# The ELU stage: GpSimd adds the exponentials to the rows of x two groups ahead

### What is the reference?

```python
def _layernorm(x, axis=-1, eps=1e-05):
    m = jnp.mean(x, axis=axis, keepdims=True)
    v = jnp.var(x, axis=axis, keepdims=True)
    return (x - m) / jnp.sqrt(v + eps)
...
    x = x + _L0_ffn_ref(_layernorm(x)[None], ...)[0]      # mixture
    x = x + _L1_gnn_ref(_layernorm(x), src, dst, ...)      # attention, ends in elu(sum of messages)
    # _L1_ffn_ref: weights = _layernorm(x) @ wr; the best half of the rows gets an MLP; + _layernorm(x)
```

### What was edited?

GpSimd gets a second addition per group, `mix`, which adds the exponentials to the fetched rows of x in place, for group g+2 ahead of its old addition for group g. VectorE's two operations on a whole group become one, max(o, 0) + elu_xg. The -1 goes into the addition that ends the mixture, whose result is the x that is stored and fetched here (the layer norm between is unmoved by a constant). Quotients and exponentials run two groups ahead, where they ran one group ahead.

```diff
@@ -1258,7 +1258,7 @@
                     tt(e2t[:, q, :], e2[:, q, :], px[:, q, :], ALU.mult).then_inc(e2t_kept, 1)
                 dve.wait_ge(out_done, g + 1)
                 xg = K.x[:, ds(g * GW, GW), :]
-                own.then(dve.tensor_tensor(xg, xg, po[:, :, :], ALU.add))
+                own.then(dve.scalar_tensor_tensor(out=xg, in0=xg, scalar=-1.0, in1=po[:, :, :], op0=ALU.add, op1=ALU.add))
                 dve.sem_inc(added, 1)
                 stats_of(dve, own, K, st, xg, g * GW, GW, passed)
                 if not last(g):
@@ -1920,8 +1920,8 @@
         dots = ph.sb("dots", [P, GW])
         weights_in = ph.sem("weights_in")
         loaded, rows_out, base_out = ([ph.sem(f"{x}{i}") for i in range(2)] for x in ("loaded", "rows_out", "base_out"))
-        chain, passed, low_ready, exped, used, settled, rooted, scaled, normed, based, weighted = (
-            ph.sem(x) for x in ("chain", "passed", "low_ready", "exped", "used", "settled", "rooted", "scaled", "normed",
+        chain, passed, low_ready, exped, mixed, used, settled, rooted, scaled, normed, based, weighted = (
+            ph.sem(x) for x in ("chain", "passed", "low_ready", "exped", "mixed", "used", "settled", "rooted", "scaled", "normed",
                                 "based", "weighted"))
         block = ph.block()
 
@@ -1976,13 +1976,10 @@
                 dve.tensor_scalar(m[h][:, :, :], o[h][:, :, :], 0.0, None, ALU.min).then_inc(low_ready, 1)
 
             def rows_of(g, h):
-                dve.wait_ge(exped, g + 1)
-                own.then(dve.scalar_tensor_tensor(out=o[h][:, :, :], in0=o[h][:, :, :], scalar=0.0, in1=m[h][:, :, :],
-                                                  op0=ALU.max, op1=ALU.add))
-                dve.wait_ge(loaded[h], (g - h) * 8 + 16)
+                dve.wait_ge(mixed, g + 1)
                 dve.wait_ge(based, g + 1)
-                own.then(dve.scalar_tensor_tensor(out=xv[h][:, :, :], in0=o[h][:, :, :], scalar=-1.0,
-                                                  in1=xg[h][:, :, :], op0=ALU.add, op1=ALU.add))
+                own.then(dve.scalar_tensor_tensor(out=xv[h][:, :, :], in0=o[h][:, :, :], scalar=0.0,
+                                                  in1=xg[h][:, :, :], op0=ALU.max, op1=ALU.add))
                 dve.sem_inc(used, 1)
                 for i in range(GW):
                     own.did(dve.bn_stats(st[h][:, i, 0:6], xv[h][:, i, :]))
@@ -2010,18 +2007,21 @@
                                                   op0=ALU.mult, op1=ALU.mult))
                 dve.sem_inc(scaled, 1)
 
-            QUOTIENTS, ROWS, WEIGHTS, SCALES = 3, 2 + 2 * GW, GW + 2, 2
+            QUOTIENTS, ROWS, WEIGHTS, SCALES = 3, 1 + 2 * GW, GW + 2, 2
             PER = QUOTIENTS + ROWS + WEIGHTS + SCALES
             quotients(0, 0)
+            quotients(1, 1)
             dve.wait_ge(weights_in, 32)
 
             def body(g, h):
-                own.turn(QUOTIENTS - WEIGHTS, g, PER)
+                own.turn(2 * QUOTIENTS - WEIGHTS, g, PER)
                 if isinstance(g, int) and g == 0:
-                    own.base, own.k = QUOTIENTS, 0
+                    own.base, own.k = 2 * QUOTIENTS, 0
+                if last(g):
+                    own.base -= QUOTIENTS
                 rows_of(g, h)
-                if not last(g):
-                    quotients(g + 1, 1 - h)
+                if not far(g):
+                    quotients(g + 2, h)
                 if not (isinstance(g, int) and g == 0):
                     weights_of(g - 1, 1 - h)
                 scales(g, h)
@@ -2030,15 +2030,18 @@
 
         @block.scalar
         def _(act):
-            act.wait_ge(low_ready, 1)
-            act.activation(m[0][:, :, :], m[0][:, :, :], ACT.Exp).then_inc(exped, 1)
+            def exponentials(g, h):
+                act.wait_ge(low_ready, g + 1)
+                act.activation(m[h][:, :, :], m[h][:, :, :], ACT.Exp).then_inc(exped, 1)
+
+            for h in range(2):
+                exponentials(h, h)
 
             def body(g, h):
                 act.wait_ge(settled, g + 1)
                 act.activation(rs[h][:, :], st[h][:, :, 7], ACT.Sqrt, bias=K.eps[:, 0:1]).then_inc(rooted, 1)
-                if not last(g):
-                    act.wait_ge(low_ready, g + 2)
-                    act.activation(m[1 - h][:, :, :], m[1 - h][:, :, :], ACT.Exp).then_inc(exped, 1)
+                if not far(g):
+                    exponentials(g + 2, h)
                 act.wait_ge(scaled, g + 1)
                 act.wait_ge(rows_out[h], (g - h) * 8 + 16)
                 for i in range(GW):
@@ -2051,7 +2054,17 @@
         def _(pool):
             pool.sem_inc(based, 2)
 
+            def mix(g, h):
+                pool.wait_ge(exped, g + 1)
+                pool.wait_ge(loaded[h], (g - h) * 8 + 16)
+                pool.tensor_tensor(xg[h][:, :, :], xg[h][:, :, :], m[h][:, :, :], ALU.add).then_inc(mixed, 1)
+
+            for h in range(2):
+                mix(h, h)
+
             def body(g, h):
+                if not far(g):
+                    mix(g + 2, h)
                 pool.wait_ge(normed, g + 1)
                 pool.wait_ge(base_out[h], (g - h) * 8 + 16)
                 pool.tensor_tensor(bs[h][:, :, :], xv[h][:, :, :], xr[h][:, :, 0:D], ALU.add).then_inc(based, 1)
```

### Where does the old version spend its time?

The page is one execution under the profiler, slowest core; times in us unless marked ns, Lnnn a source line. Parts: engine busy times, 40 slices in busy tenths (PEclk is TensorE's granted clock), DMA queues, the critical chain, the costliest instruction groups (busy, mean ns, idle before and its releaser), DMA issues. The chain is left out here.

```text
span 12170.3 us, 136831 instructions
## 1 busy us (share of the span) xinstructions
PE 5738.5 (47%) x23283; PEld 4315.8 (35%) x23284; DVE 4794.1 (39%) x13971; ACT 1595.0 (13%) x3524; POOL 5054.2 (42%) x5289
## 2 busy tenths in 40 slices
PE   5633333333342222322225999555555555555139
PEld 4522222222242222222224555444444444444126
DVE  6722222222232222222224322455555555555831
ACT  1100000000000000000001333222222222222411
POOL 0155555555515555555552000344444444444231
PEclk5555555555555555555555899666666666666559
DMA  2111110111111000000000001323322332233320
GB/s 63 29 19 19 19 19 19 19 19 19 19 31 31 10 10 10 10 10 10 10 10 4 15 17 36 92 83 88 86 85 83 88 86 85 83 88 88 115 75 20
DMA packets 380969, 523.05 MB, mean 43 GB/s; under 512 B 148710, under 2 KB 278046, under 8 KB 380700
## 3 DMA queue, kind: packets, MB, share of 16 engines
q0 software_dynamic: 198928, 349.25, 11.8%
q1 hardware_dynamic: 180812, 170.51, 4.5%
q10 hardware_dynamic: 960, 0.00, 0.0%
HBM read 450.68 MB, written 68.72 MB: 43 GB/s over the span
## 5 line engine op out<-in xcount | busy, mean ns | idle before, releaser
L694 POOL DMA_INDIRECT conv_rows<-table,conv_idx x3328 | 3151.5, 947 | 2712.4 <-ACT conv_idx L682 1757.3
L747 PE MATMUL conv_pm<-conv_rows,conv_sel 128*128 x7040 | 1831.2, 416 | 4131.8 <-issue 2620.5
L747 PEld LDWEIGHTS conv_pm<-conv_rows,conv_sel 128*128 128x128 f32 x7040 | 1612.6, 324 | 4350.5 <-issue 4350.3
L1538 POOL DMA_INDIRECT att_rows<-ft_rows,att_idx x1760 | 1677.5, 953 | 3094.8 <-ACT att_idx L1552 2576.9
L736 DVE TENSOR_TENSOR acc<-acc,conv_pm 128x64 f32 (+1 forms) x3520 | 714.2, 203 | 3108.2 <-issue 2597.6
L1714 PE MATMUL att_pm<-att_rows,att_sel 128*128 128x264 f32 x3520 | 1394.4, 538 | 468.2 <-issue 340.1
L720 DVE TENSOR_SCALAR conv_sel<-iota,edges,edge_w 128x128 f32<-128x128 f32 x3528 | 1015.2, 354 | 1173.1 <-issue 1146.7
L1714 PEld LDWEIGHTS att_pm<-att_rows,att_sel 128*128 128x128 f32 x3520 | 872.7, 265 | 850.2 <-issue 641.9
L1850 DVE TENSOR_TENSOR sums<-sums,att_pm 128x264 f32 x1760 | 748.7, 425 | 213.6 <-PE att_pm L1714 160.5
L682 ACT ACTIVATE conv_idx<-sources 128x8 int32 x416 | 86.7, 208 | 5657.9 <-PE conv_pm L747 4691.9
L1793 DVE TENSOR_TENSOR_SCAN att_my<-att_fl,att_cc,att_mx 128x128 f32<-128x128 bf16 x110 | 53.2, 484 | 1383.5 <-ACT att_cc L1606 1383.5
(11 more groups left out here) (342 smaller groups left out, 6126.3 us busy)
## 6 DMA issues: line engine op xcount, KB each, us to landing
att_bc<-places SPq DMA_DIRECT2D x110, 512.0 KB
conv_rows<-table,conv_idx POOLq DMA_INDIRECT x3328
att_rows<-ft_rows,att_idx POOLq DMA_INDIRECT x1760
ft_rows<-proj_ft SPq DMA_DIRECT2D x25, 544.0 KB
x_normal<-elu_xr SPq DMA_DIRECT2D x25, 514.0 KB
x_spilled<-x_rows SPq DMA_DIRECT2D x25, 512.0 KB
elu_xg<-x_spilled SPq DMA_DIRECT2D x25, 512.0 KB
t_xg<-x SPq DMA_DIRECT2D x24, 512.0 KB
```

The costliest lines, as they stand in the source:

```text
L694: pool.indirect_dma_start(out=rows[:, k, :], out_offset=None, in_=table, in_offset=bass.IndirectOffsetOnAxis(ap=idx[:, k:k + 1], axis=0)). ...
L747: ins = nc.tensor.matmul(pm[q][:, i, :], sel[:, q * QUAD + i, :], rows[:, ds(slots[i], 1), :].rearrange("p a c -> p (a c)"), start=True, s ...
L1538: pool.indirect_dma_start(out=rows[:, k, :], out_offset=None, in_=K.ftd, in_offset=bass.IndirectOffsetOnAxis(ap=idx[:, k:k + 1], axis=0)). ...
```

### How fast was the old version?

| | |
|---|---|
| time, median of 3 runs | 12159.15 us (12153.24 to 12163.8) |
| profiled execution, its own time | 12171.98 us |
| its span in the profile | 12170.3 us |
| ELU stage, from its first quotient to the start of GpSimd's last addition | 11339.25 to 11602.0 us |
| busy in 11340 to 11604 (264 us) | VectorE 219.00, ScalarE 148.56, GpSimd 66.01, TensorE 0.00 us; DMA share 0.46 at 146 GB/s |
| mixture, 6830 to 7540 (710 us) | TensorE 702.02, VectorE 208.50 us |
| the mixture's last addition, L1261 | 25 instructions, median 1221 ns |

### What did the forecast say?

VectorE set the pace before; the prediction had a new ring of waits set the turn, +25 us, less about 6 to 8 us at the tail: +18 us, 12177 us, 8 times in 10 between 12158 and 12204.

### What happened to the run time?

About level: a run takes 0.48% more time than it did.

The changed kernel takes 12217.83 us (median of 8 runs, 12213.21 to 12227.74) against 12160.43 us of the kernel before on the same chip (8 runs, 12153.24 to 12164.85). The ratio is 1.0048, 95% interval 1.0037 to 1.0059: slower by 57 us.

What follows compares the result with a forecast made beforehand.

Steps and rivals of the forecast that it cites:

- One operation and its gap, about 1.4 us a turn, comes back: VectorE, each turn of the stage: one 1.22 us operation and its gap go, alone giving back some 35 us.
- The mixture is unmoved: The mixture: held by TensorE, its last addition keeps its size, so nothing moves there.
- GpSimd's old addition now stands behind the fetch: GpSimd's in-order queue: the old addition for g stands behind the mix of g+2, which waits for that group's fetch.
- This closes a ring of 11.5 us, with two stores back to back: Addition, store, store, fetch, landing, mix, addition: about 11.5 us a turn against 10.38, some 22 turns, +25 us.
- The last turns return some 6 to 8 us: Tail: the last two groups have no mix and run by VectorE's shorter turn, returning about 6 to 8 us.
- Slower if the additions take 2.9 us and the transfers stretch; then a turn of 12.6 us and 12202 us: GpSimd's additions at their longest, three transfers half a microsecond longer; slower by over 0.2%, chance 0.38.

### Why was the prediction wrong?

I forecast 12177 us, between 12158 and 12204, and within 0.2% of before as the likeliest; the kernel took 12217.83 us, a ratio of 1.0048. A turn is the distance between two groups in this stage, as a mean over 24: 10.38 us before, 12.70 us after.

**The main cause.** GpSimd's additions and VectorE's quotients, minimum, sums and dot products don't get through at the same time: whichever starts second is held until the first is done. Taking one addition of 1.22 us from VectorE put a second one of over 2 us on GpSimd (the mix), and that holds VectorE for longer than the operation it took away. The numbers that show it: an extra addition on GpSimd for which nobody waits, put into the kernel before, made it slower by a ratio of 1.0031, with a 0.19 us operation of VectorE stretched to 1.57 us. The exponentials added by VectorE again, with all else as changed, gave 0.9996. And the new addition cut to 8 of 256 columns and put behind GpSimd's old one, so that both were nearly out of VectorE's way, gave 0.9979 and a turn of 9.28 us. In the changed kernel VectorE's untouched operations grew by 41.6 us (minimum), 32.2 us (dot products) and 10.5 us (quotients); the operation taken away had used 30.6 us. VectorE waited for the new addition for only 2.6 us in the whole stage, so the time is in the held operations and not in a wait for the exponentials.

The Trainium skill states this rule on its page "SBUF — State Buffer", in "Who interferes with whom": VectorE in a 2-port mode, or with two SBUF inputs while GpSimd's operation reads SBUF, contends with GpSimd for one pair of ports, and the second to issue blocks fully. The traces agree: a held quotient took 3.25 us where 1.22 is its own length, and the statistics, which read one tile, took 414 ns beside the additions in the kernel before and 414 ns away from them in the changed one.

**Step by step.**

- "One operation and its gap, about 1.4 us a turn, comes back": right. VectorE's own turn is 9.0 us, and 9.28 was measured when the additions were nearly out of its way.
- "The mixture is unmoved": right, its last addition takes 1220 ns against 1221, and the changed kernel reached the ELU stage no later than the kernel before.
- "GpSimd's old addition now stands behind the fetch": right, and it matters. With the two additions swapped the turn was 11.30 us instead of 12.70, and the ratio 1.0021 instead of 1.0048.
- "This closes a ring of 11.5 us, with two stores back to back": this step failed. I priced GpSimd's additions for GpSimd's queue alone and put what they do to VectorE at nothing. The three groups of operations above grew by 84 us, nearly 4 us in each of the 22 turns between the first and the last, and these took 13.0 us each instead of 11.5. The ring exists, but it runs through VectorE: the second store waits for VectorE's dot products, and those are held by the additions, so the stores left at 11489.71 and 11492.19, 2.5 us apart. In the turn that follows, the fetch left at 11493.11 and landed after 4.5 us, the two additions took 5.4 us, the second store left 2.1 us behind them, and the next fetch 0.6 us later: 12.55 us, and 13.1 on average over 21 fetches. The missing 1.5 us of 22 turns are 33 us of the 41 us between forecast and measurement. VectorE's own work with the held time in it fills the turn as well, so the two can't be told apart in this kernel, and what the ring would take without the holding no run shows.
- "The last turns return some 6 to 8 us": wrong, and most of what is left of the 41 us. Between the starts of the last two new-x operations lay 10.0 us (11636.88 to 11646.88), against 9.7 us before (11583.78 to 11593.50). GpSimd still had the last mix and an old addition in that turn, and they held two tiny operations behind VectorE's dot products, which take 0.23 us otherwise. Timeline of the changed kernel:

```profile
11641.59 2.39 POOL L2060 TENSOR_TENSOR elu_xg<-elu_xg,elu_m 128x1024 f32<-128x1024 f32 x1 [7.45 <-DMA elu_xg<-x_spilled]
...
11641.83 2.18 DVE L1999 TENSOR_SCALAR wv<-elu_dots,elu_brt 128x4 f32<-128x4 f32 x1
11643.92 2.21 DVE L2000 TENSOR_SCALAR elu_xr<-elu_dots,elu_brt 128x4 f32<-128x4 f32 x1
11643.95 2.16 POOL L2070 TENSOR_TENSOR elu_bs<-elu_xv,elu_xr 128x1024 f32<-128x1024 f32 x1
```

- "Slower if the additions take 2.9 us and the transfers stretch; then a turn of 12.6 us and 12202 us": the nearest to what came, but for another reason. The additions took 2.85 and 2.66 us on average, because VectorE held them, and VectorE's own share of the holding was not in it.

The price was there to be read before. In the kernel before, the additions ran beside the statistics; they began while VectorE's sum in front of these was still running, and no large operation of VectorE began behind one of them, except at the very end of the stage. Timeline of the kernel before:

```profile
11601.95 2.41 POOL L2057 TENSOR_TENSOR elu_bs<-elu_xv,elu_xr 128x1024 f32<-128x1024 f32 x1 [5.20 <-ACT elu_xr L2045]
...
11602.26 2.38 DVE L1999 SCALAR_TENSOR_TENSOR elu_junk<-elu_xr,elu_wrt 128x256 f32<-128x256 f32 x1
```

A dot product with a mean of 438 ns takes 2.38 us here, beside an addition. The other direction stood in the spread of GpSimd's addition, 2407 to 2939 ns. Timeline of the kernel before:

```profile
11479.17 1.22 DVE L1984 SCALAR_TENSOR_TENSOR elu_xv<-elu_o,elu_xg 128x1024 f32<-128x1024 f32 x1 [0.21 <-DVE elu_o L1980]
...
11479.53 2.90 POOL L2057 TENSOR_TENSOR elu_bs<-elu_xv,elu_xr 128x1024 f32<-128x1024 f32 x1 [7.81 <-ACT elu_xr L2045]
11480.55 1.40 DVE L1988 BATCH_NORM_STATS2 elu_st<-elu_xv 128x6 f32<-128x256 f32 x4
```

The addition took 2.90 us, of which 0.86 us lay before VectorE's sum ended at 11480.39, and it ended 2.04 us after the sum. I took that spread for GpSimd's own, and put 2.5 to 2.65 us into the sum.

### What carries over to other kernels?

Before moving an elementwise operation from VectorE to GpSimd, look in the trace at what VectorE does at the time when it would run. Beside the statistics, which read one tile, it was free here; beside products, dot products or a float32 minimum it cost VectorE 2.3 us a turn in the better order (11.30 less 9.0), where 1.4 us had been saved. Every VectorE instruction looked at here that was far longer than the same instruction elsewhere, with no idle time before it, had an addition of GpSimd in the same microseconds: look there first. And if an operation that waits for a transfer is put ahead of another in a queue that works in order, the other one moves in time too, and may leave the only place where it was free.

### What did the runs show of the hardware?

- The holding is total and doesn't ask for size: a 128x32 operation of 187 ns took 1.57 us beside a 128x1024 addition on GpSimd, and a 128x4 operation of 0.23 us took 2.18 us.
- It works both ways: GpSimd's addition takes 2.17 us undisturbed, 3.15 us when a quotient of VectorE is in front and 2.90 us behind a sum, and in both cases it ended 2.04 us after VectorE's operation.
- Statistics ran undisturbed beside the additions: 414 ns in the kernel before, where the two overlap, and 414 ns in the changed one, where they hardly do. The reciprocal also kept its 353 ns, but no row shown here has it beside an addition.
- Cutting the new addition to 1/32 did not pay by itself (ratio 1.0008, turn 10.73 us); with it also behind the old addition the turn was 9.28 us. So where GpSimd's old addition fell was worth about 1.4 us a turn, as with the whole mix (12.70 to 11.30).
